# Reciprocal roots of four layer norms: nine vector steps against one power instruction on GpSimd

**Profiler page.** One profiled execution on the slowest core, in us unless ns is written; L12 is line 12 of the kernel. 1 busy time (PEld: TensorE's weight loads), 2 busy tenths in 40 slices (PEclk: granted clock), 3 DMA queues, 4 the chain that ended last, 5 costly groups with the idle time before them and its releaser, 6 DMA issues.

```text
span 1045.8 us, 14016 instructions
## 1 busy us (share of the span) xinstructions
PE 683.2 (65%) x3861; PEld 444.6 (43%) x3862; DVE 638.2 (61%) x1745; ACT 306.8 (29%) x730; POOL 312.6 (30%) x290
## 2 busy tenths in 40 slices
PE   0447367887878868888693668434699979993000
PEld 0214124535344344353450234131598878983000
DVE  4355988787987897879877977867511211215111
ACT  0322052263343622534330433111233323330000
POOL 0046550000000000000000077720477357734774
PEclk9977776986988969979795687655555656555555
DMA  2953310000001000000000020010234334432111
GB/s 54 378 114 61 64 17 1 21 1 21 1 0 22 1 1 21 1 1 1 1 1 0 1 105 27 25 27 0 57 107 110 90 88 107 112 92 77 37 35 38
DMA packets 80752, 49.98 MB, mean 48 GB/s; under 512 B 54592, under 2 KB 73408, under 8 KB 79552
## 3 DMA queue, kind: packets, MB, share of 16 engines
q1 hardware_dynamic: 72512, 40.99, 14.9%
q0 software_dynamic: 8192, 8.40, 3.0%
HBM read 17.87 MB, written 23.10 MB: 39 GB/s over the span
## 4 chain that ended last, share of the span: by engine, by line
PE 47%; DVE 26%; issue 10%; ACT 7%; POOL 6%; SPq 2%; DMA 1%; DVEq 0%; POOLq 0%; ACTq 0%
PE wide L699 11%; PE outp L922 11%; POOL idx_all L516 6%; PE wide L798 5%; DVE ht L1124 4%; PE outp L730 3%; PE outp L825 3%; PE outp L782 3%; PE outp L829 3%; PE wide L720 2%; DVE xca L1023 2%; PE wide L722 2%; DVE xn L1025 2%; ACT xt L540 1%; PE trp L688 1%
## 5 line engine op out<-in xcount | busy, mean ns | idle before, releaser
L504 POOL DMA_INDIRECT xs_dram<-xn_all,x_rows x128 | 129.3, 1010 | 544.6 <-DVEq L1254 506.2
L1297 DVE TENSOR_TENSOR ering<-outp,idx_all 128x64 f32<-128x64 f32 x256 | 39.4, 216 | 166.9 <-PE outp L922 166.9
L922 PE MATMUL outp<-moe_w,ht 128*128 x512 | 116.4, 406 | 17.0 <-issue 8.5
L798 PE MATMUL wide<-ffn_wd,ht 128*128 128x512 f32 x256 | 118.9, 614 | 1.7 <-DVEq L1105 1.7
L922 PEld LDWEIGHTS outp<-moe_w,ht 128*128 128x128 f32 x512 | 108.3, 313 | 24.1 <-issue 24.1
L650 ACT ACTIVATE ht<-wide,moe_b 128x128 f32<-128x128 f32 x256 | 73.2, 368 | 152.5 <-PE wide L699 148.3
L688 PE MATMUL trp<-ident,xs 128*128 128x128 f16 x384 | 37.4, 259 | 107.0 <-DVEq L1050 51.0
L699 PE MATMUL wide<-ering,moe_w 128*128 128x128 f16 x768 | 96.3, 297 | 11.0 <-DVEq L1247 5.1
L540 ACT ACTIVATE xt<-trp 128x512 f16<-128x512 f16 (+1 forms) x56 | 34.4, 662 | 213.5 <-PE trp L688 213.5
L699 PEld LDWEIGHTS wide<-ering,moe_w 128*128 x768 | 87.2, 145 | 17.6 <-issue 12.9
L688 PEld LDWEIGHTS trp<-ident,xs 128*128 128x128 f16 x384 | 29.7, 117 | 119.8 <-issue 118.9
(11 more groups left out here) (203 smaller groups left out, 1183.6 us busy)
## 6 DMA issues: line engine op xcount, KB each, us to landing
xs_dram<-xn_all SPq DMA_DIRECT2D x8, 1024.0 KB, 15.2
ys_dram<-ering SPq DMA_DIRECT2D x64, 128.0 KB
idx_all<-idx_dram SPq DMA_DIRECT2D x8, 512.0 KB, 5.5
h_all<-in_L_ffn_W SPq DMA_DIRECT2D x8, 512.0 KB, 7.1
xs_dram<-xn_all,x_rows POOLq DMA_INDIRECT x128, 2.1
idx_all<-in_L_ffn_b SPq DMA_DIRECT2D x1, 2048.0 KB, 7.6
out<-h_all SPq DMA_DIRECT2D x8, 256.0 KB, 2.6
ering<-xs_dram SPq DMA_TRANSPOSE x64
```

The lines of the kernel that those rows point to most:

```text
L504: pool.indirect_dma_start(out=xs_dram[half][:, :], out_offset=bass.IndirectOffsetOnAxis(ap=x_rows[half][:, k, t:t + 1], axis=0), in_=xn_al ...
L798: last = pe.matmul(wide[t % 4][:, :], ht[:, parity(q), c, t * P:(t + 1) * P], ffn_wd[:, c, :, :].rearrange("p e d -> p (e d)"), start=(c = ...
L922: last = pe.matmul(outp[o][:, j * D:(j + 1) * D], hbt[u][:, j * P:(j + 1) * P], moe_w2[:, bass.ds(e, 1), :].rearrange("p a n -> p (a n)"), ...
```

**Starting point.**

- device time, median of 3 runs: 1045.3 us (1044.86 to 1046.49)
- profiled execution, its own time: 1047.63 us
- profiled execution, span of its trace: 1045.8 us
- TensorE (PE) busy: 683.2 us, 65% of the span
- DVE busy: 638.2 us, 61%
- ScalarE (ACT) busy: 306.8 us, 29%
- GpSimd (POOL) busy: 312.6 us, 30%
- one unit (338.7 to 406.9 us): 68.20 us: PE busy 55.66, DVE 57.98, ACT 27.85, POOL 0.00

**Task.**

```python
def _layernorm(x, axis=-1, eps=1e-05):
    m = jnp.mean(x, axis=axis, keepdims=True)
    v = jnp.var(x, axis=axis, keepdims=True)
    return (x - m) / jnp.sqrt(v + eps)

h = _L0_tok_ref(x, ...)                    # two table rows, tanh
h = h + _L0_attn_ref(_layernorm(h))        # softmax(h h^T / 8) h
h = h + _L0_ffn_ref(_layernorm(h), ...)    # 8 experts, the best one
h = h + _L1_attn_ref(_layernorm(h), ...)   # silu, 5-tap convolution, silu, linear scan
h = h + _L1_ffn_ref(_layernorm(h), ...)    # 64 experts, the best two
```

**Modification.** In units 2 to 6 the nine DVE steps that compute the reciprocal roots are replaced by one GpSimd instruction, `pow` with -0.5, on the 128x8 variances; DVE signals after the variance and waits for the root before it normalizes. Between signal and wait DVE does other work in three of the four norms: the maxima of the router logits (stage 2), the scan (stage 1, in every unit with a back; it stood before that norm) and the one-hot rows of the next sequence (stage 3; they stood behind that norm's split). The norm of stage 0 has nothing in between.

```diff
+        neg_half = sb("neg_half", [P, T])
...
+        var_ready, root_ready = sem("var_ready"), sem("root_ready")
...
+        ROOT_UNITS = range(2, LAST)
...
+            pool.memset(neg_half[:, :], -0.5).then_inc(consts, 1)
...
+            for n in range(len(ROOT_UNITS) * len(LN)):
+                pool.wait_ge(var_ready, n + 1)
+                pool.tensor_tensor(stat[:, 2, :], stat[:, 1, :], neg_half[:, :], ALU.pow).then_inc(root_ready, 1)
...
+            def root():
+                x, y, t_, v = (stat[:, k, :] for k in (1, 2, 3, 5))
+                step(dve.tensor_scalar(y.bitcast(I32), x.bitcast(I32), -0.5, float(RSQRT_SEED), ALU.mult, ALU.add))
+                step(dve.tensor_tensor(t_, y, y, ALU.mult))
+                step(dve.tensor_tensor(t_, t_, x, ALU.mult))
+                step(dve.tensor_scalar(v, t_, RSQRT_FIT[2], RSQRT_FIT[1], ALU.mult, ALU.add))
+                step(dve.tensor_tensor(v, v, t_, ALU.mult))
+                step(dve.scalar_tensor_tensor(y, v, RSQRT_FIT[0], y, ALU.add, ALU.mult))
+                step(dve.scalar_tensor_tensor(t_, y, -0.5, y, ALU.mult, ALU.mult))
+                step(dve.tensor_tensor(t_, t_, x, ALU.mult))
+                step(dve.scalar_tensor_tensor(y, t_, 1.5, y, ALU.add, ALU.mult))
...
-            def layernorm(src, s):
+            def layernorm(src, s, on_pool=False, meanwhile=None):
...
                 step(dve.tensor_scalar(stat[:, 1, :], stat[:, 1, :], 1.0 / D, LN_EPS, ALU.mult, ALU.add))
-                x, y, t_, v = (stat[:, k, :] for k in (1, 2, 3, 5))
-                step(dve.tensor_scalar(y.bitcast(I32), x.bitcast(I32), -0.5, float(RSQRT_SEED), ALU.mult, ALU.add))
...
+                if on_pool:
+                    roots[0] += 1
+                    dve.sem_inc(var_ready, 1)
+                if meanwhile:
+                    meanwhile()
+                if on_pool:
+                    dve.wait_ge(root_ready, roots[0])
+                else:
+                    root()
                 halves(lambda t: dve.tensor_tensor(xn[s][:, t, 0:D], xc[:, t, :],
                                                    bc(stat[:, 2, t].unsqueeze(2), [P, HALF, D]), ALU.mult))
...
             def unit(q, front=True, back=True, pre=True):
                 prev, s = q.before(), parity(q)
+                on_pool = q.n in ROOT_UNITS
+                early = back and 0 < prev.n != LAST - 1
                 if back:
-                    layernorm(h[1 - s][:, :, :], 1 - s)
+                    layernorm(h[1 - s][:, :, :], 1 - s, on_pool, (lambda: top_values(prev.before())) if early else None)
                     split(2, 1 - s)
-                if back and 0 < prev.n != LAST - 1:
-                    top_two(prev.before())
+                if early:
+                    top_indices(prev.before())
                 if back:
                     convolution(prev)
                 if front:
                     context(q)
+                if front:
+                    layernorm(h[s][:, :, :], s, on_pool, (lambda: scan(prev)) if back else None)
+                    split(1, s)
+                elif back:
+                    scan(prev)
                 if back:
-                    scan(prev)
-                if front:
-                    layernorm(h[s][:, :, :], s)
-                    split(1, s)
-                if back:
-                    add_ssm(prev)
-                if pre:
+                    add_ssm(prev, on_pool, (lambda: one_hot(q.after())) if pre else None)
+                elif pre:
                     one_hot(q.after())
...
                 if pre:
-                    first_rows(q.after())
+                    first_rows(q.after(), on_pool)
```

More of the change, by code:

```diff
@@ L475, in _ @@
                       allow_small_or_imprecise_dtypes=True).then_inc(consts, 1)
-            pool.wait_ge(consts, 8)
+            pool.wait_ge(consts, 9)
             pool.tensor_copy(ident16[:, :], ident[:, :]).then_inc(consts, 1)
@@ L658, in _ @@
         def _(pe):
-            pe.wait_ge(consts, 9)
+            pe.wait_ge(consts, 10)
             pe.wait_ge(w_loaded, 16 * N_SETUP_LOADS)
@@ L1009, in _ @@
             dve.wait_ge(decay_ready, 1)
-            dve.wait_ge(consts, 9)
+            dve.wait_ge(consts, 10)
             step(dve.tensor_tensor(fold[:, :], ident[:, 0:D], ident[:, D:P], ALU.add))
@@ L1041, in layernorm @@
                 step(dve.scalar_tensor_tensor(y, t_, 1.5, y, ALU.add, ALU.mult))
+            roots = [0]
+            def layernorm(src, s, on_pool=False, meanwhile=None):
+                alone(dve)
+                step(dve.tensor_reduce(stat[:, 0, :], src, AX, ALU.add))
+                halves(lambda t: dve.scalar_tensor_tensor(xc[:, t, :], bc(stat[:, 0, t].unsqueeze(2), [P, HALF, D]), -1.0 / D,
+                                                          src[:, t, :], ALU.mult, ALU.add))
+                halves(lambda t: dve.tensor_tensor(xn[s][:, t, 0:D], xc[:, t, :], xc[:, t, :], ALU.mult))
+                halves(lambda t: dve.tensor_reduce(stat[:, 1, t], xn[s][:, t, 0:D], AX, ALU.add))
+                all_done()
+                step(dve.tensor_scalar(stat[:, 1, :], stat[:, 1, :], 1.0 / D, LN_EPS, ALU.mult, ALU.add))
+                if on_pool:
[7 more added lines that the diff above has]
+                    root()
                 halves(lambda t: dve.tensor_tensor(xn[s][:, t, 0:D], xc[:, t, :],
@@ L1133, in scan, with add_ssm @@
                 dve.sem_inc(scan_done, 1)
-            def add_ssm(q):
+            def add_ssm(q, on_pool, meanwhile):
                 s = parity(q)
@@ L1141, in add_ssm @@
                 step(dve.tensor_tensor(h_all[:, q.tiles(), :], h[s][:, :, :], bc(ssm_b2[:, :].unsqueeze(1), SH), ALU.add))
-                layernorm(h_all[:, q.tiles(), :], s)
+                layernorm(h_all[:, q.tiles(), :], s, on_pool, meanwhile)
                 split(3, s)
@@ L1150, in logits, with top_values @@
                 dve.sem_inc(logits_read, 1)
-            def top_two(q):
+            def top_values(q):
                 s = parity(q)
@@ L1158, in top_two, with top_indices @@
                 step(last)
+            def top_indices(q):
+                s = parity(q)
                 alone(dve)
@@ L1170, in one_hot, with first_rows @@
                 dve.sem_inc(hot_ready, 1)
-            def first_rows(q):
+            def first_rows(q, on_pool=False):
                 s = parity(q)
                 dve.wait_ge(tanh_done, q + 1)
-                layernorm(h[s][:, :, :], s)
+                layernorm(h[s][:, :, :], s, on_pool)
                 split(0, s)
@@ L1188, in unit @@
                     context(q)
-                if back:
-                    scan(prev)
-                if front:
-                    layernorm(h[s][:, :, :], s)
-                    split(1, s)
-                if back:
-                    add_ssm(prev)
-                if pre:
+                if front:
[3 more added lines that the diff above has]
+                    scan(prev)
+                if back:
+                    add_ssm(prev, on_pool, (lambda: one_hot(q.after())) if pre else None)
+                elif pre:
                     one_hot(q.after())
@@ L1208, in unit @@
                 if back and prev.n in (LAST - 2, LAST):
-                    top_two(prev)
+                    top_values(prev)
+                    top_indices(prev)
             def route(half):
```

**Forecast.** Five units of about 68.2 us, paced in turn by DVE (next sequence's layer norm) and TensorE (most of the rest); norm gains of 0.6, 0.1, 0.1 to 0.2 and none sum to 0.8 us a unit, 4 in five: 1041.6 us, range 1038.5 to 1053.

**Outcome.** The kernel needs nearly the same time, 0.31% more.

The change took 1049.62 us (1045.29 to 1050.76) beside 1045.73 us before: ratio 1.0031 (95% interval 1.0023 to 1.0040), so about 3.2 us slower by the ratio; the two medians lie 3.9 us apart. Timed twice more it stood at 1.0059 (1.0046 to 1.0072) and 1.0039 (1.0027 to 1.0052).

What follows compares the result with a forecast made beforehand.

Steps and rivals of the forecast that it cites:

- 0.8 us in each of five units: All four norms of a unit: gains 0.6, 0.1, 0.1 to 0.2 and none, summed to 0.8 us, 4 us in five.
- The price of the trip: First norm (attention): power on 128x8 estimated at 1.0 us plus 0.2 for two hand-overs, against 1.82 us of steps removed.
- the expected 0.6 us: First norm (attention): gain per unit, 1.82 us less the trip; TensorE passes on at most about 0.95 plus some later waits.
- Second norm: TensorE idled 2.70 us for it; the scan (2.29 us) moves behind the variance, so the wait moves: gain about 0.1 us.
- Third norm: Before the convolution: root's 1.82 us out, maxima already there, TensorE waits 0.36 us for it: gain 0.1 to 0.2 us.
- The strongest way to slower that was named: Power at 3 us for eight columns: first norm loses 1.4 us, third about 1.2 per unit, about 1058 us; slower 0.26 overall.

**Why the prediction was wrong.**

The prediction was 1041.6 us, 0.4% faster, by 0.8 us in each of five units (4 us off the 1045.3 before make 1041.3, so the sum was carried over slightly off); measured was 0.3% slower (ratio 1.0031): within the range given, but on the other side.

**The main cause.** In the five units nothing was won, because the trip to GpSimd takes as long as the nine steps that it replaces, 1.81 us against 1.85; and outside them the new order of work lost. With the power on GpSimd and the order of work left alone the kernel took 1.0003 (0.9990 to 1.0015) times as long as before; with the new order in these five units besides, 1.0006 (0.9995 to 1.0017). The loss of 1.0031 to 1.0059 comes with the new order in the units around them (1, 7 and the last), where the root is still nine DVE steps. Two of these matter. With the new order of the last unit undone and all else of the change kept, the ratio fell from 1.0039 to 0.9999 (0.9985 to 1.0012) on one chip; with that of unit 1 undone instead, from 1.0039 to 1.0016 (1.0001 to 1.0030). In the last unit the maxima of the router logits stand ahead of the nine steps; they take 1.1 us and hide nothing, and the trace shows this unit 1.25 us longer than before when this part alone was put into the kernel before (62.36 against 61.11 us). The whole then took 1.0004 (0.9989 to 1.0019), which is too wide to tell such a loss from none.

**The price of the trip (first norm, of the next sequence's attention).** The prediction took 1.0 us for the power on 128x8, with bounds of 0.58 and 4.6 from a row for 128x1, and 0.2 us for the two hand-overs, so 1.2 us against 1.82 for the steps removed. The power took 1.64 us, the hand-overs 0.17. The normalization began 1.81 us after the variance instead of 1.85: the expected 0.6 us were 0.04, and TensorE's wait for this norm went from 0.95 us to 0.91. This mis-sized term alone takes away most of the forecast sum. The row for one column could not give the price of eight: 0.58 us for one and 1.64 for eight make, as an estimate from two points, 0.15 us a column on 0.43 fixed.

**Second norm (of the 8 experts).** The prediction saw that the scan, moved behind the variance, would take back what the root gave, and put the gain at 0.1 us. This held: TensorE's wait of 2.70 us for the norm turned into one of 2.77 us for the scan, and its transposes started no earlier. The scan is the dear part of the order: with a cheap instruction in place of the power (the root left out) the kernel took 0.983 of the time with the scan where it was, 0.999 with it moved, and 0.981 with it alone put back.

**Third norm (ahead of the convolution).** The forecast was 0.1 to 0.2 us. The maxima fit into the trip, but the trip ends no earlier than the nine steps did (1.88 us to the normalization, 1.85 before), and TensorE's wait stayed at 0.41 us (0.36 before).

**A shorter wait is handed on unevenly.** The prediction added up what each norm gives and let the units pass it on. Three steps (0.61 us) left out of the first norm in five units made the kernel 1.9 us faster (0.1 to 3.7) of 3.05 taken out: 0.8 us lay in four of the units, where 2.4 were taken out, and 2.5 us between the activations of units 6 and 7. Six steps instead of nine in all four norms left a unit at 68.3 us, while TensorE's mean granted clock went from 0.87 to 0.85 and its busy time in the unit from 55.6 to 57.2 us. A trip of 0.37 us with the scan in its old place brought a unit to 64.8 us. No run had a trip of 1.2 us, so whether it would have brought the forecast 4 us is open.

**What the prediction left out.** It summed over the five units and never asked what the new order does where the root stays on DVE. The diff makes the order hold in every unit and the GpSimd root in five. Besides the last unit, unit 1 matters: with its new order the unit of the eighth sequence ran the same matmuls 0.8 and 0.77 us slower at the low clock, 1.4 us in all; with the new order of unit 1 undone this was gone. The strongest way to slower that was named, a power that costs by the column at some 3 us, was not what happened: trip and steps took the same time.

**What stays open.** How the order of unit 1 reaches unit 7 through five equal units is not shown; the wait ahead of the slow matmuls differs by 0.2 us at most. Nor is it settled how the loss divides between the two places. By the traces, 1.25 and 1.4 us together with 0.4 us in the middle units make 3.1 us, close to the 3.2 first measured; yet undoing either alone gave back 3.4 to 4.2 us on one chip, and undoing it in units 1 and 7 together gave back 4.7 us on another. In the traces of the first of these chips the 64 experts took 313.8 us in the change, 311.2 and 310.9 in the two others, at 0.54 and 0.55 of the clock; another trace of the change had 311.9 and the kernel before 315.2, so this part varies by itself and is not explained.

**What to carry to other kernels.**

Moving work to an idle engine helps the path only if the hand-over, the instruction and the way back take less than the steps removed: here 1.81 us against 1.85, and 29 us less of DVE's busy time bought nothing. Price the instruction at its own shape. Work that is moved into a wait hides there only while the wait exists; without it the same work stands ahead of a result that somebody waits for, so look at every place where the new order applies, also those where the offload does not. The cheaper way lay in the steps themselves: without the second refinement (the last three of the nine steps; largest relative error of the root 2.6e-5 instead of 1.5e-7) in all four norms the kernel took 1034.69 us, 0.9898 of before.

**What the runs showed of the hardware.**

- Power on GpSimd took 0.58 us for 128x1 and 1.64 for 128x8; as an estimate from these two, 0.15 us a column on 0.43 fixed. A product of 128x8 took 0.20 us. The Trainium skill (GPSIMD Engine Reference, section 3.1, Elementwise) gives about 2.6 cycles an element for a two-input operation such as an add; the product's row does not contradict it.
- From the end of the DVE step ahead of it to the start of the DVE step behind it a trip to GpSimd took 1.81 us with an instruction of 1.64 us and 0.37 with one of 0.20: 0.17 us for the two hand-overs.
- The four middle units averaged 68.2 to 68.5 us or 64.8 in nearly all these traces: with 0, 0.6, 1.2 or 2.4 us less of root steps in a unit 68.2 to 68.4, with a trip of 0.37 us instead of 1.85 in four norms and the scan in its old place 64.8. (Exceptions: the new order with all roots on DVE, 69.3, and one trace each of the change and of the change with the last unit put back, 69.0.) The clock has a part in it: the mean granted clock of a unit was 0.87 before, 0.85 with six steps, 0.89 with the short trip. Of the 3.4 us that the short trip saved, 1.1 were less busy time of TensorE (54.59 us instead of 55.66) and the rest shorter waits.
- A small difference in a wait of TensorE (4.75 to 4.79 us against 4.60 to 4.72, six traces each) went with a granted clock of 0.56 or 0.79 in the 7 us behind it, read in one trace of either kind. That the wait itself decides is not shown.
